# Token rows scattered in two halves, and slots zeroed as single rows after the layer weights

## What was changed

Every scatter of 1088-byte rows becomes two of 544 bytes, the second with an offset of 136 words into the row, and the counts that wait for scatters double. The blank rows are written with one row of 1088 bytes for each of 128 partitions, by three DMAs for every eight experts (24 in all) instead of one with three consecutive rows to a partition (8 in all); the dummy token numbers of the three tiles are now the same 128. The first of these DMAs is issued when the eight loads of layer weights have landed (`s_w`), where before it was issued as soon as GpSimd came to it.

```diff
--- before.py
+++ after.py
@@ -185,7 +185,7 @@
             x_g[:, :, :].rearrange("p t d -> p (t d)"), xT_g[:, :, :].rearrange("p k n -> p (k n)"))]
         sg = sb("sg", [P, 2, CAP])
 
-        blank = xgT2[:, :, :, :].rearrange("p b k n -> p (b k n)")[:, 0:TJ * RW].rearrange("p (j c) -> p j c", c=RW)
+        blank = xgT2[:, :, :, :].rearrange("p b k n -> p (b k n)")[:, 0:RW]
         hh = sb("hh", [P, 2, 2, CAP])
 
         yo = [t[:, b * TJ * D:(b + 1) * TJ * D].rearrange("p (j d) -> p j d", d=D)
@@ -382,7 +382,7 @@
 
             sp.wait_ge(s_flags, 1)
             for q in range(2):
-                sp.wait_ge(s_scat[q], 16 * TOPK * TG * G // 2)
+                sp.wait_ge(s_scat[q], 32 * TOPK * TG * G // 2)
             get, start = notes(sp, 0)
 
             def loads(e, u):
@@ -437,7 +437,7 @@
             pool.memset(tri[:, :], 1.0)
             pool.memset(sel[:, :], 1.0)
             pool.memset(onesb[:, :], 1.0)
-            pool.memset(blank[:, :, :], 0.0)
+            pool.memset(blank, 0.0)
             pool.iota(e_off_i[:, :], [[SPACED, E]], base=0, channel_multiplier=0)
             pool.iota(iota_i[:, :], [[1, E]], base=0, channel_multiplier=0)
             pool.memset(onesf[:, :], 1.0)
@@ -454,7 +454,7 @@
             pool.affine_select(out=selv, in_=selv, compare_op=ALU.is_ge, fill=0.0, base=0,
                                pattern=[[-3, K0], [0, R0]], channel_multiplier=1)
 
-            pool.iota(blank[:, :, TOK].bitcast(I32), [[1, TJ]], base=N, channel_multiplier=TJ).then_inc(s_const, 1)
+            pool.iota(blank[:, TOK:TOK + 1].bitcast(I32), [[0, 1]], base=N, channel_multiplier=1).then_inc(s_const, 1)
             pool.wait_ge(s_const, 3)
             pool.affine_select(out=selv, in_=selv, compare_op=ALU.is_ge, fill=0.0, base=2,
                                pattern=[[3, K0], [0, R0]], channel_multiplier=-1)
@@ -467,25 +467,27 @@
             pool.memset(zrow[:, :], 0.0).then_inc(s_const, 1)
             pool.memset(wt4[:, :, :], 0.0).then_inc(s_wz, 1)
             pool.memset(hh[:, :, :, :], 0.0).then_inc(s_hz, 1)
-            by_expert = slots_d.rearrange("(e q) c -> e q c", q=SPACED)[:, 0:CAP, :].rearrange("e (p j) c -> p e (j c)", p=P, j=TJ)
+            pool.wait_ge(s_w, 16 * 8)
+            by_expert = slots_d.rearrange("(e q) c -> q e c", q=SPACED)
             for e in range(0, E, EI):
-                pool.dma_start(by_expert[:, e:e + EI, :], blank[:, :, :].rearrange("p j c -> p (j c)").unsqueeze(1).to_broadcast([P, EI, TJ * RW]))\
-                    .then_inc(s_init, 16)
+                for j in range(TJ):
+                    pool.dma_start(by_expert[j * P:(j + 1) * P, e:e + EI, :], blank.unsqueeze(1).to_broadcast([P, EI, RW])).then_inc(s_init, 16)
             pool.wait_ge(s_x1, 2)
             pool.wait_ge(s_const, 5)
             for j in range(2):
                 pool.dma_start(acc[j].rearrange("(p r) d -> p r d", p=P),
                                zrow[:, :].unsqueeze(1).to_broadcast([P, NROWS // P, D])).then_inc(s_acc[j], 16)
-            pool.wait_ge(s_init, 16 * E // EI)
+            pool.wait_ge(s_init, 16 * TJ * E // EI)
             for g in range(G):
                 if g:
-                    pool.wait_ge(s_scat[(g - 1) % 2], ((g - 1) // 2 + 1) * 16 * TOPK * TG)
+                    pool.wait_ge(s_scat[(g - 1) % 2], ((g - 1) // 2 + 1) * 32 * TOPK * TG)
                 pool.wait_ge(s_pair, g + 1)
                 for t in range(TG):
                     for k in range(TOPK):
-                        pool.indirect_dma_start(slots_d, bass.IndirectOffsetOnAxis(sli[:, g % 2, k, t:t + 1], 0),
-                                                ctok[:, g % 2, t, :], None, bounds_check=SLOTS - 1, oob_is_err=False)\
-                            .then_inc(s_scat[g % 2], 16)
+                        for lo in (0, RW // 2):
+                            pool.indirect_dma_start(slots_d, bass.IndirectOffsetOnAxis(sli[:, g % 2, k, t:t + 1], 0),
+                                                    ctok[:, g % 2, t, lo:lo + RW // 2], None, element_offset=lo,
+                                                    bounds_check=SLOTS - 1, oob_is_err=False).then_inc(s_scat[g % 2], 16)
 
             pool.wait_ge(s_flags, 1)
             get, start = notes(pool, 0)
@@ -548,7 +550,7 @@
                     act.activation(base[:, g * TG + 2 * h:g * TG + 2 * h + 2, :],
                                    bank[4 + h][:, :].rearrange("p (t d) -> p t d", d=D), ACT.Copy).then_inc(s_base, 1)
                 if g >= 2:
-                    act.wait_ge(s_scat[g % 2], (g // 2) * 16 * TOPK * TG)
+                    act.wait_ge(s_scat[g % 2], (g // 2) * 32 * TOPK * TG)
                 for t in (0, 2):
                     act.wait_ge(s_cp, TG * g + t + 1)
                     act.activation(ctok[:, g % 2, t, 0:D], bank[COND[t]][:, 0:D], ACT.Copy).then_inc(s_cta, 1)
@@ -711,7 +713,7 @@
                 if g:
                     slots_of_choices(g - 1)
                 if g >= 2:
-                    dve.wait_ge(s_scat[g % 2], (g // 2) * 16 * TOPK * TG)
+                    dve.wait_ge(s_scat[g % 2], (g // 2) * 32 * TOPK * TG)
                 for t in (1, 3):
                     dve.wait_ge(s_cp, TG * g + t + 1)
                     v.tensor_copy(ctok[:, g % 2, t, 0:D], bank[COND[t]][:, 0:D]).then_inc(s_ctv, 1)
```

## The program it belongs to

```
x = x + L0_ffn(L0_cond(x))          # mixture of 8 low-rank maps, per token
h = L1_cond(x)                      # W[id] @ x + b[id], one of 16 per sequence
scores = softmax(h @ gate_w.T);  topk_w, topk_idx = top_k(scores, 6), normalised
C = 2 * (A + E - 1) // E            # A = 2048 * 6 assignments, E = 64: C = 384 slots an expert
buf = zeros((E, C, D)).at[se, pos_c].add(where(valid, h[st], 0))
g, u = buf @ w_gate.T, buf @ w_up.T           # F = 176
eo = (silu(g) * u) @ w_down.T
y = zeros_like(h).at[st].add(eo[se, pos_c] * weight * valid)
return x + y + shared_swiglu(h)     # FS = 352
```

## Baseline

| what | value |
|---|---|
| median of 3 runs | 629.74 us (628.29 to 636.45) |
| the profiled execution's own time | 632.35 us |
| its span | 630.6 us |
| mean granted clock of TensorE | 0.933 of full speed |
| busy share TensorE, VectorE, ScalarE, GpSimd | 80%, 49%, 30%, 50% |
| `slot_rows<-ctok` scatters of GpSimd (L486) | 96, 95.7 us busy |
| `slot_rows<-xgT` blank rows (L472) | 8 DMAs of 3264 KB, 42.9 us from issue to landing (median) |
| DMA | 146.48 MB, 230 GB/s of HBM traffic over the span |

### One profiled run, no edit

One profiled execution on the slowest core, in us unless ns is written; L12 is line 12 of the kernel. 1 busy time (PEld: TensorE's weight loads), 2 busy tenths in 40 slices (PEclk: granted clock), 3 DMA queues, 4 the chain that ended last, 5 costly groups with the idle time before them and its releaser, 6 DMA issues.

```text
span 630.6 us, 11464 instructions
## 1 busy us (share of the span) xinstructions
PE 506.2 (80%) x2483; PEld 362.6 (57%) x2484; DVE 309.2 (49%) x811; ACT 187.8 (30%) x398; POOL 313.3 (50%) x259
## 2 busy tenths in 40 slices
PE   0695036989989899979999959998788998999820
PEld 0442024454543455557888838887576877889720
DVE  8731024376574772235355525655255555455424
ACT  0021001122112211124344424544244544445410
POOL 8301000047574676713667636666354746665740
PEclk9998567999989999999999979999799999999975
DMA  6999999678595222247999959999779999999879
GB/s 196 411 420 418 420 417 400 201 227 275 165 320 206 99 97 99 106 125 204 193 229 229 247 114 207 240 240 239 165 185 208 242 241 241 197 259 216 142 143 306
DMA packets 91097, 146.48 MB, mean 232 GB/s; under 512 B 11585, under 2 KB 72881, under 8 KB 90993
## 3 DMA queue, kind: packets, MB, share of 16 engines
q1 hardware_dynamic: 62624, 83.30, 43.3%
q0 software_dynamic: 28368, 61.75, 37.7%
HBM read 81.18 MB, written 63.83 MB: 230 GB/s over the span
## 4 chain that ended last, share of the span: by engine, by line
PE 68%; SPq 10%; DMA 7%; DVE 7%; issue 6%; ACT 1%; POOLq 0%; POOL 0%; DVEq 0%
PE bank L1066 25%; PE bank L1087 9%; PE bank L1088 9%; PE bank L1006 5%; DMA x_g<-in_x 5%; PE bank L1047 5%; PE bank L927 3%; SPq L354 3%; PE bank L1018 3%; PE bank L877 3%; SPq L353 2%; PE bank L948 2%; SPq L361 2%; DVE M L742 2%; DVE OH L737 1%
## 5 line engine op out<-in xcount | busy, mean ns | idle before, releaser
L486 POOL DMA_INDIRECT slot_rows<-ctok,sli x96 | 95.7, 997 | 121.8 <-DVE sli L682 91.8
L497 POOL DMA_INDIRECT acc<-sil,sids x64 | 99.2, 1551 | 88.1 <-ACT sil L592 63.9
L497 POOL DMA_INDIRECT acc<-OH,sids x63 | 97.5, 1548 | 53.9 <-ACT OH L592 24.3
L1066 PE MATMUL bank<-xgT,wb 128*128 128x192 f32 (+9 forms) x384 | 84.6, 373 | 17.8 <-issue 17.3
L1066 PEld LDWEIGHTS bank<-xgT,wb 128*128 128x128 f32 (+1 forms) x384 | 65.0, 196 | 31.5 <-issue 21.7
L1088 PE MATMUL bank<-wt,hh 128*128 128x256 f32 x254 | 76.0, 381 | 0.0
L841 DVE TENSOR_TENSOR hh<-sg,bank 48x384 f32<-48x384 f32 x64 | 35.6, 556 | 73.5 <-ACT sg L581 71.0
L1088 PEld LDWEIGHTS bank<-wt,hh 128*128 128x128 f32 x254 | 48.6, 191 | 6.7
L579 ACT ACTIVATE sg<-bank 128x384 f32<-128x384 f32 x64 | 31.4, 490 | 54.3 <-PE bank L1066 54.2
L592 ACT ACTIVATE sil<-bank,wcol 128x256 f32<-128x256 f32 x64 | 29.7, 473 | 54.9 <-PE bank L1088 52.5
L592 ACT ACTIVATE OH<-bank,wcol 128x256 f32<-128x256 f32 x64 | 29.8, 473 | 51.3 <-PE bank L1088 49.3
(11 more groups left out here) (179 smaller groups left out, 693.2 us busy)
## 6 DMA issues: line engine op xcount, KB each, us to landing
slot_rows<-xgT POOLq DMA_DIRECT2D x8, 3264.0 KB, 42.9
cw<-slot_rows SPq DMA_DIRECT2D x127, 136.0 KB
cw<-in_cW SPq DMA_DIRECT2D x64, 256.0 KB, 4.3
wb<-in_wblk SPq DMA_DIRECT2D x32, 496.0 KB, 3.9
h0T<-in_wblk SPq DMA_DIRECT2D x16, 496.0 KB
hT<-in_wblk SPq DMA_DIRECT2D x16, 496.0 KB
acc<-zrow POOLq DMA_DIRECT2D x2, 2432.0 KB
cw<-acc SPq DMA_DIRECT2D x8, 512.0 KB, 6.5
```

What stands on the lines that cost most here:

```text
L486: pool.indirect_dma_start(slots_d, bass.IndirectOffsetOnAxis(sli[:, g % 2, k, t:t + 1], 0), ctok[:, g % 2, t, :], None, bounds_check=SLOTS ...
L497: pool.indirect_dma_start(acc[u % 2], bass.IndirectOffsetOnAxis(sids[:, u % SR, j:j + 1], 0), yo[u % UE][:, j, :], None, compute_op=ALU.ad ...
L1066: ins = mm(bank[o][0:m, 0:n], w(b, c), xgT[u % UE][:, c, 0:n], start=c == 0, stop=c == DC - 1)
```

## Timing with the edit

The edit cost 14.8% of the run time.

| what | before | after |
|---|---|---|
| median of ten runs each | 631.51 us | 725.77 us |
| ratio | | 1.1484, 95% interval 1.1444 to 1.1525 |
| span of the profiled execution | 630.6 us | 721.8 us |
| scatters of token rows | 96, 95.7 us busy | 192, 190.0 us busy |

A forecast was written before the change was run, and what follows sets the result against it. GpSimd's dispatch of 192 scatters was taken to bound the kernel, ending at 375 us instead of 271.4; 630 + 104 later + 2 of low clock = 736 us. Predicted 735 us, range 705 to 752.

The forecast's parts named there:

- A scatter costs by the instruction, not by its bytes: GpSimd's issue of token-row scatters: half rows still take 0.97 us plus about 0.30 us before the next, 1.28 us each.
- The sum of the dispatch: GpSimd's scatters before the expert loop: 192 x 1.28 = 246 us, plus three landings of about 2.4 us, 253 us.
- Dispatch becomes the path: Before the expert loop: slot waits vanish, scatters end at 375 us instead of 271.4, 104 us later, and TensorE idles.
- The first scatter at about 122 us: Front of the kernel: scatters wait for the zeroing, expected to end at 110 to 130 us; before, they began at 132.4.
- A larger share for the loads: Front of the kernel: 1088-byte rows instead of 3264 and a later start bring the second group's x up to 30 us sooner.
- The start of the expert loop: TensorE in the kernel before: shared layer until 276.4 us, experts from 282.4 us; the loop's 348 us stay unchanged.
- Two microseconds of low clock: TensorE idles before the expert loop, which costs perhaps 2 us of low clock.
- The price of the faster outcome: Halves issue in 0.64 us, dispatch needs its old 138 us, the front loses 30 us: about 605 us; faster 0.02.

## Looking back

### Why the prediction was right, and where a step missed

**The main cause.** The kernel became slower by 94.3 us (631.51 to 725.77) because GpSimd issues 192 scatters of token rows instead of 96, one after the other, at the same 1.28 us each (0.97 us and a gap of 0.30), and the expert loop can't begin before the last has landed. With the split scatters alone, and blank rows written as before, the kernel took 744.91 us where 628.85 was the time before: 116 us more. With the new blank rows alone it took 616.19, 12.7 us less.

**A scatter costs by the instruction, not by its bytes: right.** The prediction took 0.97 us and a gap of 0.30 us for half rows as for whole ones. The trace shows 974 ns for 544-byte rows and 972 for 1088-byte rows. With 64 rows instead of 128 in each of the 192 scatters the median was 902 ns and the kernel took 732.4 us, so the number of rows hardly counts either. Nor do busy neighbours: from 320 to 360 us no other compute engine worked, and a scatter still took 0.97 us. By the Trainium skill, "DMA: Bandwidth & Descriptors", section "Anatomy of one DMA — SWDGE (gpsimd) path", the time to generate descriptors is small, and many can be emitted before the added cost shows. The medians of 902 and 972 ns agree in that 64 more rows add only 70 ns, though they do show it.

**The sum of the dispatch: right.** 192 x 1.28 us and three landings were put at 253 us. The dispatch took 253.8 us, with 64 us for a group.

**Dispatch becomes the path: right.** Before, the dispatch ended at 271.4 us and TensorE's shared layer at 276.4. After, the dispatch ended at 364.5; TensorE was done with the shared layer at 310.8 us and then idle for 57.7 us, from 320 to 360 us at a granted clock of 0.50, the lower level of 1.2 GHz, while GpSimd was busy. The DMA engines were 16% busy from 320 to 340 us, so neither bandwidth nor the doubled number of writes was the limit.

**The first scatter at about 122 us: mis-sized.** It came at 110.7 us. The scatters must wait for the blank rows, and the prediction let these end between 110 and 130 us because a later stretch with rows of about 1 KB had moved only 262 GB/s. The DMA engines were only 0.79 busy in that stretch, so it did not show what such rows can reach. Written as single rows the blank rows ended at 109.8 us, and the stretches of 20 us up to 140 us moved between 366 and 405 GB/s from 20 us on. Slots were ready at 106.5 us, 25 us earlier than before, since the second group's x was asked for at 48.0 us instead of 66.8 and took 25.0 us instead of 31.4. These 11 us more than cover the 9 us between the 735 us forecast and the 725.77 us measured.

**A larger share for the loads: right, and the traces show how.** The prediction gave it to the shorter rows and a later start together. The later start hardly counts: the first blank rows were issued at 16.3 us instead of 13.8, and with the new blank rows started without the wait for the layer weights (and whole-row scatters) the first slots were ready at 105.9 us too. The DMA engines were full in both kernels. By the Trainium skill, "DMA: Bandwidth & Descriptors", section "Queues, rings and completion order", each DMA engine takes turns between queues packet by packet. The traces agree: from 30 to 50 us GpSimd's queue had 1149 packets and SyncE's, which loads, 1147 before, and 1585 and 1589 after. What changed is the length of GpSimd's packets, 6528 bytes (two rows of 3264) before and 4352 (four rows of 1088) after, against 1024 for a load's. So the loads moved 76.5 GB/s instead of 55.5, while the total fell from 420 to 402 GB/s. GpSimd was also held for 43 us among its many small DMAs, but its queue did not run dry before 72.2 us, and the second group's x landed at 73.0, so the hold is not what let it through.

**The start of the expert loop: misread, without effect.** The prediction placed it at 282.4 us in the kernel before, but the first expert matmul on tokens stood at 278.4, two microseconds behind the shared layer. From the end of the dispatch to that matmul it was 7.0 us before and 6.7 after, so the shift of the dispatch, 93.1 us, passed nearly whole into the start of the loop, 92.8 us.

**Two microseconds of low clock: not seen in the total.** TensorE came from idleness and was granted 0.50 until 375 us; its first twelve expert matmuls on tokens took 2.93 us where the same twelve took 1.59 before. But from the first of them to the end it took 352.2 us before and 350.6 after.

**Why the new blank rows gain 22 us here and 13 alone.** With whole-row scatters, later groups still wait for their own slots, and the third group's x then met GpSimd's writes and took 26.3 us instead of 5.3: until 108.8 us these were the blank rows, until 124.9 the zeros of the two accumulators. The first slots came 24 us earlier, but the shared layer ended only 16 us earlier and the kernel gained 12.7 us. Once the dispatch is one unbroken row of instructions, only its first start counts, and all of the 21.7 us come through: 114.8 - 21.7 = 93.1. The medians agree, 116 us lost with the split alone and 94.3 with both changes.

**The price of the faster outcome.** Should halves have cost half, the prediction put the kernel at about 605 us, with 30 us gained in front; 630 less 30 is 600. With whole-row scatters and the new blank rows the kernel took 616.19 us, so the gain in front was priced too high there as well.

### What to carry to other kernels

Count indirect DMAs of GpSimd by instructions: here one costs 1.28 us of issue whether its rows have 544 or 1088 bytes, and 64 rows instead of 128 save 0.07 us, so don't split them. (No run went beyond 128 rows or 1088 bytes.) Before splitting them, compare count times cost with the window they run in; 96 just fitted beside TensorE, 192 did not. When loads on the path share the DMA engines with large background writes, look at the packets of both queues: packets of 4352 instead of 6528 bytes left the loads 76.5 instead of 55.5 GB/s. But the gain has to be followed through the later groups: with whole-row scatters, of 24 us at the first slots 13 reached the end.

### What the runs showed of the hardware that was not expected

After 15 DMAs of 1088 KB GpSimd did not issue the next for 42.5 us (42.8 and 43.4 in the two other kernels with 24 of them); with 8 of 3264 KB it issued all at once. By the packets of the trace all 16.7 MB of the 15 had been written, the last packet at 72.2 us, before the 16th was issued at 73.4, and GpSimd's queue stood empty for 4.2 us. What ends the hold, and whether the number of DMAs or of rows starts it, stays open. GpSimd's timeline of the kernel after:

```profile
16.30 14.57 POOL L474 DMA_DIRECT2D slot_rows<-xgT  x15 [2.57 <-DMA gTs<-in_gT]
73.38 7.92 POOL L474 DMA_DIRECT2D slot_rows<-xgT  x9 [42.51 <-issue]
```

An issue took 0.89 us in both forms, so writing as single rows cost 14 us more of GpSimd's time. With the hold, the zeros of the accumulators were issued at 81.3 us instead of 51.2; no instruction waited for their landing.

Two queues that both had work shared the DMA engines one packet for one, 1585 to 1589 and 1149 to 1147 in 20 us, whatever the packets' length, so the bytes divided as the lengths did: 325.1 to 76.5 GB/s for packets of 4352 and 1024 bytes.
